# A two-layer graph kernel: the remainders a_lo on VectorE and their roundings on ScalarE

## What was changed

GpSimd's function for remainders goes, and with it the wait on its rounding's semaphores; VectorE gets one like it and loses its own rounding. ScalarE's list gets the roundings of units 8 to 13 in slots 1 to 7. The calls are placed anew in the lists of VectorE and ScalarE; GpSimd's bias additions follow each other at the end of its slot.

```diff
-            def a_lo_unit(f, g, back, u):                       # GpSimd
-                h, jt = divmod(u, NT)
...
-                TT(a_lo[:, jt, cols], unit[:, u % UR, :], a_hi[:, jt, cols].bitcast(F32), ALU.subtract)\
-                    .then_inc(a_lo_done, 1)
...
                 if back:
                     norm_scale(g, 1, var_done, rstd_done, shift_done)
-                elif front:
...
+                if front:
                     for nt in range(NT):
                         add_bias(f, nt)
...
                     a_hi_unit(f, g, back, 7)                    # ScalarE
                     xw_copy(f, g, back, 3)
                     exp_unit(f, 13)
+                    a_hi_unit(f, g, back, 8)
                     xw_copy(f, g, back, 4)
+                    a_hi_unit(f, g, back, 9)
+                    xw_copy(f, g, back, 5)
+                    a_hi_unit(f, g, back, 10)
                 x1t_hi_copy(g, 0)
                 x1t_hi_copy(g, 1)
                 if front:
-                    xw_copy(f, g, back, 5)
                     exp_unit(f, 14)
+                    a_hi_unit(f, g, back, 11)
...
+                    a_hi_unit(f, g, back, 12)
                     exp_unit(f, 15)
                     qk_hi_copy(g, 0)
                 qk_hi_copy(g, 1)
+                if front:
+                    a_hi_unit(f, g, back, 13)
...
-            def a_hi_unit(f, g, u):                             # VectorE
+            def a_lo_unit(f, u):
                 h, jt = divmod(u, NT)
-                if u == HI_ON_DVE[0]:
-                    dve.wait_ge(hop_done, nth(g, 2 * NT, 2 * NT))
-                dve.wait_ge(alpha_done, nth(f, UNITS, u + 1))
-                V.tensor_copy(a_hi[:, jt, h * HALF:(h + 1) * HALF], unit[:, u % UR, :]).then_inc(a_hi_dve, 1)
+                dve.wait_ge(a_hi_act, nth(f, UNITS, u + 1))
+                cols = slice(h * HALF, (h + 1) * HALF)
+                V.tensor_tensor(a_lo[:, jt, cols], unit[:, u % UR, :], a_hi[:, jt, cols].bitcast(F32),
+                                ALU.subtract).then_inc(a_lo_done, 1)
...
                     if front:
                         for u in UNITS_AT_HOP2[it]:
                             alpha_unit(f, u)
+                    if front:
+                        for u in LO_AT_HOP2[it]:       # units 0 to 4, at hop-2 tiles 4 to 7
+                            a_lo_unit(f, u)
...
                     for u in range(10, UNITS):         # slot 0 alone
+                        a_lo_unit(f, u - 5)
                         alpha_unit(f, u)
...
                 if front:
                     alpha_unit(f, 10)
-                    a_hi_unit(f, g, 8)
+                    a_lo_unit(f, 5)
...
                     normalise_x1(g, 0)
-                    a_hi_unit(f, g, 9)
                     alpha_unit(f, 11)
-                    a_hi_unit(f, g, 10)
+                    a_lo_unit(f, 6)
                     alpha_unit(f, 12)
+                    a_lo_unit(f, 7)
+                    a_lo_unit(f, 8)
                     normalise_x1(g, 1)
...
                 if front:
-                    a_hi_unit(f, g, 11)
                     alpha_unit(f, 13)
+                    a_lo_unit(f, 9)
+                    a_lo_unit(f, 10)
...
+                    a_lo_unit(f, 11)                   # behind alpha_unit(f, 14)
...
+                    a_lo_unit(f, 12)                   # behind alpha_unit(f, 15)
                 qk_lo_part(g, 2)
                 score_unit(g, 0)
                 score_unit(g, 1)
                 qk_lo_part(g, 3)
-                for u in range(2, SU):
+                if front:
+                    a_lo_unit(f, 13)
+                score_unit(g, 2)
+                if front:
+                    a_lo_unit(f, 14)
+                for u in range(3, SU):
                     score_unit(g, u)
+                    if front and u == 8:
+                        a_lo_unit(f, 15)
```

More of the change, by code:

```diff
@@ L134, in bass_gnn_pair @@
         LO_AT_HOP2 = ((), (), (), (), (0, 1), (2,), (3,), (4,))
-        HI_ON_DVE = range(8, 14)
         XW_AT_FIRST = (0, 1, 2, 4, 6, 8, 9, 10)
-        N_DVE = len(HI_ON_DVE)
-        LO_LEFT = sum(len(us) for us in LO_AT_HOP2)
         s_par_logit = sem("s_par_logit")
@@ L195, in bass_gnn_pair @@
         lrelu_done = sem("lrelu_done")
-        a_hi_dve = sem("a_hi_dve")
         alpha_done = sem("alpha_done")
@@ L351, in _ @@
             nc.gpsimd.memset(neg_half[:, :], -0.5).then_inc(s_const, 1)
-            def a_lo_unit(f, g, back, u):
-                h, jt = divmod(u, NT)
[L355 to L363, removed]
-                TT(a_lo[:, jt, cols], unit[:, u % UR, :], a_hi[:, jt, cols].bitcast(F32), ALU.subtract)\
-                    .then_inc(a_lo_done, 1)
             def add_bias(f, nt):
@@ L423, in slot @@
                         norm_scale(g, 0, var_done, rstd_done, shift_done)
-                    if front:
-                        for u in LO_AT_HOP2[it]:
-                            a_lo_unit(f, g, back, u)
                 if back:
                     norm_scale(g, 1, var_done, rstd_done, shift_done)
-                elif front:
-                    for u in range(LO_LEFT, UNITS):
-                        a_lo_unit(f, g, back, u)
+                if front:
                     for nt in range(NT):
                         add_bias(f, nt)
[L434 to L443, removed]
             run_slots(pool, slot)
@@ L833, in slot @@
                             z_tile(f, it)
+                    for u in range(11, UNITS):
+                        a_lo_unit(f, u)
                 if not back:
@@ L861, in slot @@
                 if front:
-                    a_hi_unit(f, g, 12)
                     alpha_unit(f, 14)
+                    a_lo_unit(f, 11)
                 qk_lo_part(g, 0)
@@ L866, in slot @@
                 if front:
-                    a_hi_unit(f, g, 13)
                     alpha_unit(f, 15)
+                    a_lo_unit(f, 12)
                 qk_lo_part(g, 2)
```

## The computation

```python
def _L0_gnn_ref(X, A, Wv, bv, aw, ab, Wk, bk):
    Xw = X @ Wv + bv
    sj = Xw @ aw[:d, 0]
    si = Xw @ aw[d:, 0]
    e = leaky_relu(sj[:, None, :] + si[:, :, None] + ab[0], negative_slope=0.2)
    alpha_matrix = A * jnp.exp(e)
    transition = alpha_matrix / (jnp.sum(alpha_matrix, axis=-1, keepdims=True) + 1e-12)
    H, Xk = 0, X
    for k in range(3):
        H = H + Xk @ Wk[k] + bk[k]
        Xk = einsum('bij,bjd->bid', transition, Xk)
    return relu(H)

def _L1_gnn_ref(x, adj_matrix, W_qk, W_v):
    q, k = split(einsum('bnd,ed->bne', x, W_qk), 2, axis=-1)
    v = einsum('bnd,ed->bne', x, W_v)
    scores = einsum('bnd,bmd->bnm', q, k) / 8
    w = softmax(sum(scores * adj_matrix, axis=-1, keepdims=True), axis=1)
    return w * v

x = layernorm(x + L0(x, adj, ...))
x = layernorm(x + L1(x, adj, ...))
```

## The kernel as it stood

| what | value |
|---|---|
| median of 3 runs | 851.03 us |
| span of the profiled execution | 848.3 us |
| TensorE matmuls busy | 768.7 us (91%) |
| VectorE busy | 615.4 us (73%) |
| ScalarE busy | 364.6 us (43%) |
| GpSimd busy | 429.2 us (51%), of it L364 a_lo 185.3 us |
| chain that ended last, by engine | PE 63%, DVE 25%, issue 6% |

### Its profile

The page is one execution under the profiler, slowest core; times in us unless marked ns, Lnnn a source line. Parts: engine busy times, 40 slices in busy tenths (PEclk is TensorE's granted clock), DMA queues, the critical chain, the costliest instruction groups (busy, mean ns, idle before and its releaser), DMA issues.

```text
span 848.3 us, 15415 instructions
## 1 busy us (share of the span) xinstructions
PE 768.7 (91%) x4956; PEld 657.6 (78%) x4956; DVE 615.4 (73%) x1564; ACT 364.6 (43%) x734; POOL 429.2 (51%) x430
## 2 busy tenths in 40 slices
PE   5889979999799988999799997999979998899892
PEld 5679955998579975799558995599857997589861
DVE  4774996479946798478974799657994679845555
ACT  2783552356423563235622555225642256313122
POOL 3397593527924197334953359352792418703301
PEclk7899999999899998999999999999989999999996
DMA  6252405443063322714135150543307332242042
GB/s 204 75 174 88 136 26 170 129 133 105 28 209 119 118 86 64 233 50 141 57 108 191 62 159 28 165 133 128 107 23 212 118 121 85 66 133 89 12 130 69
DMA packets 64725, 95.08 MB, mean 112 GB/s; under 512 B 5408, under 2 KB 31648, under 8 KB 64672
## 3 DMA queue, kind: packets, MB, share of 16 engines
q1 hardware_dynamic: 64672, 94.52, 34.9%
HBM read 86.11 MB, written 8.39 MB: 111 GB/s over the span
## 4 chain that ended last, share of the span: by engine, by line
PE 63%; DVE 25%; issue 6%; ACT 2%; DMA 2%; POOL 1%; DVEq 0%; SPq 0%; ACTq 0%; POOLq 0%
PE hop L936 7%; PE hop L938 6%; PE hop L937 6%; PE gen L889 6%; DVE unit L675 6%; PE hop L890 6%; PE hop L889 6%; PE hop L891 6%; DVE unit L667 4%; PE gen L890 4%; PE gen L891 4%; DVE xn L690 4%; DVE a_hi L685 3%; PE hop L1031 3%; PE si_b L1031 3%
## 5 line engine op out<-in xcount | busy, mean ns | idle before, releaser
L364 POOL TENSOR_TENSOR a_lo<-unit,a_hi 128x512 fp32r<-128x512 f32 x128 | 185.3, 1462 | 47.6 <-ACT a_hi L481 46.8
L936 PE MATMUL hop<-y_cat,a_hi 128*128 128x258 f32 x512 | 146.7, 286 | 2.7 <-DVE xw L742 1.4
L937 PE MATMUL hop<-y_cat,a_hi 128*128 128x256 f32 x512 | 144.2, 282 | 0.0
L938 PE MATMUL hop<-y_cat,a_lo 128*128 128x258 f32 x512 | 144.1, 281 | 0.0
L889 PE MATMUL hop<-z_cat,a_hi 128*128 128x256 f32 x512 | 143.5, 280 | 0.0
L890 PE MATMUL hop<-z_cat,a_hi 128*128 128x256 f32 x512 | 143.3, 280 | 0.0
L891 PE MATMUL hop<-z_cat,a_lo 128*128 128x256 f32 x512 | 142.9, 279 | 0.0
L473 ACT ACTIVATE unit<-unit,logit 128x512 f32<-128x512 f32 x128 | 92.1, 724 | 84.2 <-DVE unit L667 83.8
L675 DVE TENSOR_TENSOR unit<-unit,adj_a 128x512 f32<-128x512 f32 x128 | 126.7, 989 | 1.2 <-ACT unit L473 1.2
L421 POOL TENSOR_TENSOR xn<-xw,xn 128x256 f32<-128x256 f32 x64 | 57.5, 899 | 129.7 <-ACT xw L564 127.1
L889 PE MATMUL gen<-w_hi,xt_hi 128*128 128x260 f32 (+1 forms) x256 | 93.1, 364 | 17.8 <-DVE w_lo L651 7.8
(11 more groups left out here) (125 smaller groups left out, 1587.7 us busy)
## 6 DMA issues: line engine op xcount, KB each, us to landing
adj_a<-adjT_dram SPq DMA_DIRECT2D x128, 256.0 KB, 2.9
stage<-adj_dram SPq DMA_DIRECT2D x128, 256.0 KB, 3.1
stage<-xT_dram SPq DMA_DIRECT2D x32, 256.0 KB, 3.7
xn<-x_dram SPq DMA_DIRECT2D x16, 512.0 KB, 4.5
out_dram<-v_sb SPq DMA_DIRECT2D x16, 512.0 KB, 3.2
xw<-Wk_dram SPq DMA_DIRECT2D x3, 256.0 KB, 5.9
xn<-bk_dram SPq DMA_DIRECT2D x1, 384.0 KB, 7.1
xn<-Wv_dram SPq DMA_DIRECT2D x1, 256.0 KB, 2.8
```

The lines of the kernel that those rows point to most:

```text
L364: TT(a_lo[:, jt, cols], unit[:, u % UR, :], a_hi[:, jt, cols].bitcast(F32), ALU.subtract)\
L936: mm(o[:, 0:YL], a_hi[:, jt, rows], y_cat[:, jt, 0:YL], start=(jt == 0), stop=False)
L937: mm(o[:, 0:D], a_hi[:, jt, rows], y_cat[:, jt, YL:YL + D], start=False, stop=False)
L938: last = mm(o[:, 0:YL], a_lo[:, jt, rows], y_cat[:, jt, 0:YL], start=False, stop=(jt == NT - 1))
```

## Measured

Slower: a run takes 5.1% more time than it did.

The change made the kernel slower: 894.71 us (891.22 to 895.52, four runs) against 850.91 us (850.71 to 851.38, four runs) for the kernel before, a ratio of 1.0506 with a 95% interval of 1.0486 to 1.0525.

What follows compares the result with a forecast made beforehand. VectorE was taken to bound the kernel from hop 2 to a slot's first scores. Per slot, -11.4 removed + 7.8 remainders + 5.6 waits = +2.0 us, 14 us in seven slots, giving 865 us (836 to 882).

Steps and rivals of the forecast that it cites:

- the gain in VectorE's load: VectorE, each slot up to the scores: 11.4 us removed against 7.8 us of added remainders, before any waits.
- the low clock during the scores: TensorE's clock, 0.76 to 0.91 after the idle stretch, shouldn't come back; no time for it in the sum.
- slot 0: The first slot should stay about level, as its remainders trail by five units.
- The waits themselves: VectorE at hop-2 tiles 4 to 7 waits for ScalarE's exponential and rounding: about 1.4 us four times, 5.6 us a slot.
- 7.8 us added ahead of the scores: Thirteen of a slot's sixteen remainders, now on VectorE, lie ahead of the scores, at about 0.6 us each.
- six times 0.859 us: Six roundings leave VectorE in each slot, removing 5.2 us.
- The stretch of the adjacency products and of the normalisation: VectorE operations lengthened while GpSimd makes remainders: 4.9 us in 16 adjacency units, 2.8 us in eight normalisation tiles.
- GpSimd's bias additions left 2.6 us of stretch: Of 12.9 us a slot removed from VectorE, 1.5 us left in place because GpSimd keeps residual and bias additions.
- ScalarE's copies of xw would be late: Six more ScalarE roundings a slot also delay the copies that free TensorE's banks; no size given.
- The rival, that the waits would fall into VectorE's idle time: Four waits only fill VectorE's waiting for hop tiles: 3.6 us a slot gained, about 826 us; faster by over 0.2%: 0.27.

## Afterwards

### Why the prediction was wrong

The forecast was 865 us (836 to 882); the kernel took 894.7 us. That it would be slower, and by which waits, was right. What failed are three terms of the sum: the gain in VectorE's load was put too high, the low clock during the scores was put at no change, and slot 0 was put at level.

**Main cause of the slowdown.** VectorE now takes each remainder itself and must wait in its own list for ScalarE's rounding, and at hop-2 tiles 4 to 7 ScalarE made that rounding behind the exponential of the leaky ReLU that VectorE had just finished. VectorE stood 1.30 us four times a slot, 36.3 us in the run. With only ScalarE's order turned round at these tiles (rounding first, then the exponential) the kernel took 848.5 us, where the change had taken 894.7 us; the kernel before took 849.4 us beside the former and 850.9 us beside the latter. The idle time ahead of remainders went from 36.6 to 0.2 us. Before the change ScalarE had the same order, but it was GpSimd that waited for the roundings (46.8 us in the run), and no instruction of VectorE waited for a remainder of GpSimd.

**The waits themselves: right.** Four waits of 1.4 us, 5.6 us a slot, were forecast; four of 1.30 us came, 5.2 us.

**The gain in VectorE's load: mis-sized.** The prediction had 11.4 us of VectorE's time removed and 7.8 us added ahead of the scores, a gain of 3.6 us a slot. Without the waits it is measured by the kernel with ScalarE's order turned round, from the eviction of hop-2 tile 4 to the first remainder of k, the work of VectorE that the scores wait for. In the slot that the prediction had read this took 32.25 us (400.42 to 432.67), and 33.40 us (394.70 to 428.10) in the kernel before: a gain of 1.15 us, and 1.3 us in the mean of six slots (32.3 against 33.6 us). Three items make the difference. The durations of overlapped instructions were added where the distance from start to start counts: the five roundings ahead of that point took 1.46 + 0.33 + 0.93 + 0.90 + 0.33 = 3.95 us of VectorE's time, not six times 0.859 us. The stretch of the adjacency products and of the normalisation, read in the same way, was 4.4 + 2.6 = 7.0 us, not 7.7 us. And GpSimd's bias additions left 2.6 us of stretch, not 1.5 us: two remainders took 2.42 us beside them in place of 1.28 us, four normalisations 2.19 us in place of 1.38 us, one adjacency product 1.23 us in place of 0.68 us. So 3.95 + 7.0 - 2.6 = 8.4 us were removed and twelve remainders added 7.2 us; 1.2 us are left, which agrees.

**TensorE's clock during the scores: put at no change.** The prediction read one slot of the kernel before, with a granted clock of 0.76 as the scores begin, and counted no change of it in any slot. From the first remainder of k to the end of the slot the kernel before took 21.7 us in four of the six slots, and 22.6 and 23.2 us in the other two; the one that was read was the slowest, a slot of 101.8 us where the mean is 100.7 us. In the kernel after the change this part took 23.2 us in all six. In the 7 us behind that remainder the granted clock was 0.76 in all six slots of the kernel after (457.3 to 464.3 us is one) and in the slot of 23.2 us of the kernel before (428.1 to 435.1 us), and 1.00 in that kernel's other five, the one of 22.6 us too, whose longer time stays open. With ScalarE's order turned round it was 1.00 there (432.7 to 439.7 us is one), and the part took 21.7 us in the mean. So the change costs 1.1 us a slot here, and turning the order gave back 1.5 us beside the 5.2 us of waits. Why the stretch at the low clock falls on the scores in every slot of one kernel and in few of another was not tested. That ScalarE's copies of xw would be late was named without a price; TensorE's waits for them rose from 6.1 to 37.0 us, and fell to 10.8 us when VectorE's four waits were gone, with as many roundings in ScalarE's list; so they followed from VectorE's waits in the main.

**Slot 0: wrong.** It was forecast to stay about level, as its remainders trail by five units and so wait for nothing. Trailing was the fault: TensorE's first hop waits for the eighth remainder, and began 24.3 us behind the first adjacency product (31.27 to 55.58 us) where it had begun 16.8 us behind it (29.77 to 46.53 us). Its matmuls then took 0.42 us in the median where they had taken 0.28 us. By the seventh row sum slot 0 was 10.5 us late (69.31 against 79.81 us). Of these, 1.5 us had come before the first adjacency product; since kernels with the same list up to there began it at 29.63 to 31.27 us, that part is not laid to the change. With each remainder moved right behind the next unit the first hop began at 47.7 us and the kernel took 887.1 us, 7.6 us less. From the first adjacency product to the eviction of hop-2 tile 4 in slot 1 it took 65.8 us, against 72.5 us after the change and 63.5 us before it, so 6.7 of the 9.0 us came back.

**The rival, that the waits would fall into VectorE's idle time: refuted.** VectorE was idle ahead of evictions of hop tiles for 34.1 us both before and after, so the waits came on top.

In sum, in the profiled executions: a late start 1.5 us, slot 0 another 9.0 us, slot 1 4.3 us and six slots 30.8 us at 5.1 us, in each of which 5.2 us of waits and 1.1 us during the scores stand against 1.3 us of gain. Together that is 45.6 us, and the spans differ by 45.4 us.

### What to carry to other kernels

When a step moves from a spare engine to the bounding one, look not only at its duration but at what its input stands behind in the other engine's list: a rounding behind an exponential held up nothing on VectorE while GpSimd waited for it, and cost VectorE 5.2 us a slot once it had to wait itself. The better of the two cures tried is on the producer's side, where the rounding that is awaited goes ahead of the exponential for a later unit; moving the consumer back by a tile left 14.9 of 36.3 us of waits and made new collisions. The prologue, where every later stage waits for the first complete half, wants its own order: remainders spaced five units behind waited for nothing, but delayed the first hop by 7.5 us. And a slot read for a forecast should first be compared with its neighbours: here it was the slowest of six.

### What the runs showed of the hardware

Which operations GpSimd stretches was sharper than expected. Without the remainders on GpSimd the adjacency product (both inputs in SBUF) went from 989 to 715 ns and the normalisation from 695 to 509 ns, but the leaky ReLU, one input of which is in PSUM, stayed at 742 and 744 ns, and the product with the scores at 687 ns in both. The normalisation reads one tile in SBUF and not two, and stretched all the same; why, no run here shows. GpSimd's residual addition went from 899 to 739 ns, but its bias addition, which now runs beside VectorE's remainders and normalisation, went from 798 to 963 ns. The Trainium skill, page "SBUF — State Buffer", section "Who interferes with whom", states that a VectorE instruction with two SBUF inputs contends with a GpSimd instruction that reads SBUF, and that one with at most one SBUF input, outside the 2-port modes, goes free. What the Trainium skill states there fits one more delay of these runs: in the kernel with the remainders a tile later the adjacency product took 1.23 us beside a residual addition of 0.93 us, and 0.68 us without one. The leaky ReLU reads si_slope from SBUF and si_b from PSUM and was free, as that statement of the Trainium skill has it.

TensorE's clock showed both of its levels within one slot of the kernel after the change: matmuls of 512 columns stood 0.23 us apart before the idle stretch of 4.92 us, at 2.4 GHz (granted clock 1.00), and 0.43 us apart behind it, at 1.2 GHz, until they were 0.23 us apart again from 443.1 us on (granted clock 0.58 in the mean of 438 to 444 us).
